# A two-layer graph network on eight graphs: both ends of the kernel in a new order

## The chip, the cores and the metric

The kernel runs on one core of a Trainium2 chip. Its time is device microseconds (us), the median of several executions. One core has TensorE (PE, matrix products into the PSUM banks), VectorE (DVE), ScalarE (ACT), GpSimd (POOL), the issuing engine SyncE (SP), and 16 DMA engines that bring data from device memory into the on-chip buffer. Each engine works through its own list of instructions in order and waits on semaphores for the others.

## The reference

Eight graphs (batches) of 1024 nodes with 256 features; `adj` is a dense 1024 x 1024 matrix that is mostly zero. All values are fp32. Cut to what matters:

```python
Xw = X @ Wv + bv
sj, si = Xw @ aw[:d, 0], Xw @ aw[d:, 0]
e = leaky_relu(sj[:, None, :] + si[:, :, None] + ab[0], 0.2)
alpha = A * exp(e)
transition = alpha / (sum(alpha, axis=-1) + 1e-12)
H = X @ Wk[0] + T @ X @ Wk[1] + T @ T @ X @ Wk[2] + sum(bk)     # T is transition: two hops
x1 = layernorm(x + relu(H))
q, k = split(x1 @ W_qk.T);  v = x1 @ W_v.T
w = softmax(sum(q @ k.T / 8 * adj, axis=-1))                    # over the 1024 nodes
out = layernorm(x1 + w * v)
```

## The kernel before, in words

**Numbers in two parts.** Every fp32 operand of TensorE is split into a rounded `_hi` part (a copy on ScalarE) and a residual `_lo` (a subtraction on GpSimd or VectorE). A product is three matrix products (`mm3`, lines 860 to 862): hi by hi, hi by lo, lo by hi.

**Stages of one batch.** (1) `xw2`: eight tiles of X by Wk[2] with six columns for the logits (L860 to L862, 262 columns), from `xt_hi` and `xt_lo`. ScalarE and VectorE make `y_cat` of it (L471, L666), and `si_rows` (L897) spreads one row over the partitions. (2) VectorE makes the weights of the edges in 16 units of 128 x 512 (`alpha_unit`, L676); ScalarE rounds each (`a_hi`, L482), GpSimd takes the residual (`a_lo`, L366). (3) `xw10`: eight tiles of X by Wk[1] and Wk[0]. (4) Hop 1 (`hop1_tile`, L909 to L911): eight row tiles of 24 products each, turn about into the two banks `hop0` and `hop1`. After a tile VectorE takes the row sum, its inverse and the new features out of the bank (`row_sum`, `row_inverse`, `z_tile`); the tile after next waits for that, since it has the same bank. (5) Hop 2, the same with `z_cat`; then h, ReLU, the residual, and the first layer norm (`moments`, GpSimd's power `norm_scale`, `normalise_x1`). (6) `x1_transpose` (L954) in four groups, its hi and lo parts, `qk_half` twice, the eight `v_tile`, and 16 score units (L1010, L1011 on PE, L706 on VectorE, against tiles of `adj` in `stage`). (7) The softmax, the second norm and the output.

**The pipeline.** `run_slots` runs ten slots. Slot s does stages 1 to 3 of batch s (`front`), hop 1 to the scores of batch s - 1 (`back`) and the end of batch s - 2 (`tail`). Slot 0 has only a front, slot 1 front and back, slots 2 to 7 (a hardware loop) all three, slot 8 back and tail, slot 9 the tail alone. So each engine's list is written by hand; nothing reorders it.

**The start.** SP issues the parameters Wv, Wk[2], aw, bv and ab on its queue (L295 to L301), then four chunks of X (L265), five more parameter loads, and 16 units of adj. ScalarE and VectorE wait for all of the first five (`s_par_logit`, 80 counts). VectorE then forms products of Wv with aw and of bv with aw (L633, L635), some twenty small operations on them, and `w2_lo` (L655), for which the first `xw2` tile waits. Meanwhile PE runs 26 products of the identity (`WARM_UP`, L867), and GpSimd subtracts the four chunks of `xt_lo` (L406). After `y_cat`, ScalarE rounds w10 (L460), VectorE takes its residual (L794), and `xw10` starts.

**The last batch** (slot 8). The transposed x1 goes into `z_cat`, which hop 2 reads, so its copies wait until hop 2 is done; the transposes use the two hop banks. The order on PE is: hop 2, four groups of transposes around `qk_half` 0, scores 0 and 1, v 0, `qk_half` 1, then two scores and one v in turn. Slot 9 writes the output in two transfers of four tiles each.

## Time and profile before

| | us |
|---|---|
| median of 3 executions (lowest, highest) | 712.77 (706.66, 715.16) |
| the profiled execution, its own time | 716.27 |
| span of the profiled execution, first to last instruction | 714.4 |
| PE, DVE, ACT, POOL busy | 675.2, 449.3, 351.0, 384.4 |
| share of the span on the chain that ended last: PE, DVE, ACT | 87%, 5%, 3% |

The profile is one execution. A row of its timeline is an instruction (or several in a row that are alike), with start, length, engine, line, and in brackets the idle time before it and who ended that. Products on PE are pipelined: the length in a row is longer than the distance from one to the next. "Clock" is the share of TensorE's full clock, 2.4 GHz, that was granted: 1.00, or 0.50 (1.2 GHz).

### The profile page before, as it was taken

Reading aid. Unit: us, or ns where it says so; the run is one execution under the profiler, and the core shown is the slowest. Engines: PE = TensorE matmul, PEld = TensorE weight load, DVE = VectorE, ACT = ScalarE, POOL = GpSimd, SP = SyncE. Lnnn points to the kernel's source line nnn. Section 1 sums busy time; section 2 is a strip of 40 time slices with the busy share of each in tenths; the row PEclk is TensorE's granted clock in tenths of the full one; section 3 lists DMA queues with packets and bytes.
Section 4 is the critical chain, followed back from the end, with each engine's and each line's share of the span. In section 5 each row is a group of like instructions: output and inputs, shape, how many; then the busy total and the mean of one; then the engine's idle time right before and its main releaser. Section 6 shows DMA issues by size and latency. Waiting matters only on the chain.

```text
span 714.4 us, 14831 instructions
## 1 busy us (share of the span) xinstructions
PE 675.2 (95%) x4844; PEld 634.4 (89%) x4844; DVE 449.3 (63%) x1360; ACT 351.0 (49%) x829; POOL 384.4 (54%) x435
## 2 busy tenths in 40 slices
PE   4899999999999999999999999999999999999690
PEld 4789998999889998999889998999989998999570
DVE  5643676577666676576675675676764776663455
ACT  2482377253852458343862648434772538422332
POOL 4199278634774277732875267841786347633201
PEclk8699999999999999999999999999999999999786
DMA  8235523526172451726153371725335261505031
GB/s 278 98 117 146 196 60 106 190 75 233 49 233 63 162 191 50 244 73 220 59 166 128 99 237 45 248 76 171 122 107 186 73 231 50 174 3 175 1 118 59
DMA packets 64699, 94.87 MB, mean 133 GB/s; under 512 B 5408, under 2 KB 31648, under 8 KB 64672
## 3 DMA queue, kind: packets, MB, share of 16 engines
q1 hardware_dynamic: 64672, 94.52, 40.7%
q8 instruction: 15, 0.25, 0.1%
q14 instruction: 12, 0.10, 0.0%
HBM read 86.11 MB, written 8.39 MB: 132 GB/s over the span
## 4 chain that ended last, share of the span: by engine, by line
PE 87%; DVE 5%; ACT 3%; issue 2%; POOL 1%; DMA 1%; SPq 0%; ACTq 0%; POOLq 0%; DVEq 0%
PE hop L909 9%; PE hop L910 9%; PE hop L860 9%; PE hop L862 9%; PE hop L861 8%; PE hop L911 8%; PE gen L860 6%; PE gen L862 6%; PE gen L861 6%; PE hop L1010 2%; PE si_b L1010 2%; PE si_b L1011 2%; PE hop L1011 2%; PE hop L954 2%; PE misc L860 2%; PE misc L862 2%
## 5 line engine op out<-in xcount | busy, mean ns | idle before, releaser
L366 POOL TENSOR_TENSOR a_lo<-m_unit,a_hi 128x512 fp32r<-128x512 f32 x128 | 163.6, 1295 | 40.2 <-ACT a_hi L482 29.2
L909 PE MATMUL hop<-y_cat,a_hi 128*128 128x258 f32 x512 | 145.0, 283 | 1.0 <-POOL a_lo L366 1.0
L910 PE MATMUL hop<-y_cat,a_hi 128*128 128x258 f32 x512 | 145.1, 283 | 0.0
L860 PE MATMUL hop<-z_cat,a_hi 128*128 128x256 f32 x512 | 144.8, 283 | 0.0
L862 PE MATMUL hop<-z_cat,a_lo 128*128 128x256 f32 x512 | 144.1, 281 | 0.0
L861 PE MATMUL hop<-z_cat,a_hi 128*128 128x256 f32 x512 | 144.0, 281 | 0.0
L911 PE MATMUL hop<-y_cat,a_lo 128*128 128x258 f32 x512 | 143.3, 280 | 0.0
L427 POOL TENSOR_TENSOR xn<-xw,xn 128x256 f32<-128x256 f32 x64 | 47.3, 739 | 95.5 <-ACT xw L573 95.5
L911 PEld LDWEIGHTS hop<-y_cat,a_lo 128*128 128x128 f32 x512 | 97.5, 190 | 0.0
L909 PEld LDWEIGHTS hop<-y_cat,a_hi 128*128 128x128 f32 x512 | 96.1, 188 | 1.5 <-issue 1.4
L910 PEld LDWEIGHTS hop<-y_cat,a_hi 128*128 128x128 f32 x512 | 96.7, 189 | 0.0
L860 PEld LDWEIGHTS hop<-z_cat,a_hi 128*128 128x128 f32 x512 | 96.4, 188 | 0.0
L861 PEld LDWEIGHTS hop<-z_cat,a_hi 128*128 128x128 f32 x512 | 96.4, 188 | 0.0
L862 PEld LDWEIGHTS hop<-z_cat,a_lo 128*128 128x128 f32 x512 | 96.4, 188 | 0.0
L676 DVE SCALAR_TENSOR_TENSOR m_unit<-si_b,factor,m_unit 128x512 f32<-128x512 f32 x128 | 90.1, 740 | 6.6 <-DMA m_unit<-adjT_dram 6.3
L413 POOL TENSOR_TENSOR z_cat<-xw,z_cat 128x256 fp32r<-128x256 f32 x64 | 46.7, 735 | 76.5 <-ACT z_cat L542 75.4
L542 ACT CAST z_cat<-xw 128x256 fp32r<-128x256 f32 x64 | 26.1, 407 | 124.8 <-DVE xw L735 124.8
L860 PE MATMUL gen<-w_hi,xt_hi 128*128 128x512 f32 (+1 forms) x208 | 75.2, 362 | 10.0 <-DVE w_lo L655 8.8
L573 ACT ACTIVATE xw<-xw 128x256 f32<-128x256 f32 x64 | 26.6, 416 | 114.4 <-DVE xw L802 114.4
L482 ACT CAST a_hi<-m_unit 128x512 fp32r<-128x512 f32 x128 | 79.4, 634 | 2.0 <-DVE m_unit L676 2.0
L862 PE MATMUL gen<-w_hi,xt_lo 128*128 128x512 f32 (+1 forms) x208 | 72.9, 351 | 0.0
L861 PE MATMUL gen<-w_lo,xt_hi 128*128 128x512 f32 (+1 forms) x208 | 72.9, 351 | 0.0
(151 smaller groups left out, 1464.0 us busy)
## 6 DMA issues: line engine op xcount, KB each, us to landing
m_unit<-adjT_dram SPq DMA_DIRECT2D x128, 256.0 KB, 5.3
stage<-adj_dram SPq DMA_DIRECT2D x128, 256.0 KB, 4.2
stage<-xT_dram SPq DMA_DIRECT2D x32, 256.0 KB, 5.3
xn<-x_dram SPq DMA_DIRECT2D x16, 512.0 KB, 4.6
out_dram<-v_sb SPq DMA_DIRECT2D x16, 512.0 KB, 3.2
xw<-Wk_dram SPq DMA_DIRECT2D x3, 256.0 KB, 4.8
xn<-bk_dram SPq DMA_DIRECT2D x1, 384.0 KB, 6.7
xn<-Wv_dram SPq DMA_DIRECT2D x1, 256.0 KB, 2.9
```

Of the source, the lines that this page charges most:

```text
L366: TT(a_lo[:, jt, cols], m_unit[:, u % MR, :], a_hi[:, jt, cols].bitcast(F32), ALU.subtract)\
L413: TT(z_cat[:, it, D:2 * D], xw[:, it, 0:D], z_cat[:, it, 0:D].bitcast(F32), ALU.subtract)\
L427: TT(xn[:, it, :], xw[:, it, D:2 * D], xn[:, it, :], ALU.add).then_inc(res_done, 1)
L482: nc.scalar.copy(a_hi[:, jt, h * HALF:(h + 1) * HALF], m_unit[:, u % MR, :]).then_inc(a_hi_act, 1)
L676: V.scalar_tensor_tensor(m_unit[:, u % MR, :], si_b[h][:, :], factor[:, jt, 0:1], m_unit[:, u % MR, :], ALU.max, ALU.mult).then_inc(m_done, 1)
L860: mm(o, l_hi, r_hi, start=first, stop=False)
L861: mm(o, l_hi, r_lo, start=False, stop=False)
L862: return mm(o, l_lo, r_hi, start=False, stop=last)
L909: mm(o[:, 0:YL], a_hi[:, jt, rows], y_cat[:, jt, 0:YL], start=(jt == 0), stop=False)
L910: mm(o[:, 0:YL], a_hi[:, jt, rows], y_cat[:, jt, YL:2 * YL], start=False, stop=False)
L911: last = mm(o[:, 0:YL], a_lo[:, jt, rows], y_cat[:, jt, 0:YL], start=False, stop=(jt == NT - 1))
L1010: mm(score[u % 4][:, :], q_hi[:, rows], k_cat[:, cols], start=True, stop=False)
```

## The change

The arithmetic is the same; only the order, the waits, four buffers and the engine of three small pieces differ. Slots 2 to 7 keep their order on every engine.

1. **Parameters.** Wk[2], bv and ab are issued by ScalarE on a second queue. SP issues Wv and aw, then X. VectorE waits for Wv and aw alone (`s_par_u`), and for bv and ab after four of its six products (`s_par_c`). ScalarE waits for Wk[2] alone. PE's warm-up has 30 products in place of 26.
2. **Weights of xw10.** They have a semaphore of their own. ScalarE rounds them ahead of `y_cat`, and GpSimd takes the residual right behind `xt_lo`, in the place of `bias_sum`, which moves behind the eighth `a_lo` unit. The weights of stage 6 are loaded behind the twelfth unit of adj.
3. **First hop 1** (slot 1 alone). Row tiles 0 and 1, and 4 and 5, run as pairs: at each of the eight column tiles three products go to `hop0` and three to `hop1`, with a wait for that one `a_lo` unit. Before, tiles 0 and 4 each waited for eight units.
4. **Last batch** (slot 8). The transposed x1 goes to `xt_hi` and `xt_lo`, by way of the `gen` banks; its first two groups stand ahead of the last tile of hop 2. `qk_half` uses `misc`. PE's order behind hop 2 is new.
5. **The end** (slot 9). VectorE normalises the last two tiles beside ScalarE, and the output leaves in four transfers of two tiles.

The diff, cut to its core (the functions take `front` as a further argument, and the calls of slots 1 to 7 only change their indentation):

```diff
+        def x1t(front):
+            return (x1t_hi, x1t_lo) if front else (xt_hi, xt_lo)
+
+        def x1t_bank(front, i):
+            return hop[i % 2] if front else gen[i % 2]
+
+        def qk_bank(front, h):
+            return bank(U_QK[h]) if front else misc
+
+        def v_bank(front, j):
+            return bank(U_V + j) if front else gen[(2, 0, 1, 2)[j % 4]]
...
-        WARM_UP = 26
-        N_LOGIT, N_REST = 5, 5
+        WARM_UP = 30
+        N_U, N_C, N_W10, N_REST = 2, 2, 2, 3
...
-            load_weights(((wv_nat, Wv), (w2_raw, Wk[2])), s_par_logit)
-            sp.dma_start(aw_row, aw.rearrange("a o -> o a").to_broadcast([P, 2 * D])).then_inc(s_par_logit, 16)
-            sp.dma_start(bv_row, bv.rearrange("(o a) -> o a", o=1).to_broadcast([P, D])).then_inc(s_par_logit, 16)
-            sp.dma_start(ab_col[:, :], ab.rearrange("(o a) -> o a", o=1).to_broadcast([P, 1])).then_inc(s_par_logit, 16)
+            load_weights(((wv_nat, Wv),), s_par_u)
+            sp.dma_start(aw_row, aw.rearrange("a o -> o a").to_broadcast([P, 2 * D])).then_inc(s_par_u, 16)
...
-                        load_weights(((w10_raw[:, :, 0:D], Wk[1]), (w10_raw[:, :, D:2 * D], Wk[0]),
-                                      (wqk_raw, WqkT), (wvT_raw, WvT)), s_par_rest)
-                        sp.dma_start(bk_rows, bk.rearrange("(o k) d -> o (k d)", o=1).to_broadcast([P, K * D]))\
-                            .then_inc(s_par_rest, 16)
+                        load_weights(((w10_raw[:, :, 0:D], Wk[1]), (w10_raw[:, :, D:2 * D], Wk[0])), s_par_w10)
...
+                if not front and not back:
+                    for i in range(TPH):
+                        if i < 3:
+                            sp.wait_ge(out_done, nth(t, NT, 2 * i + 2))
+                        else:
+                            sp.wait_ge(last_dve, 2)
+                        pair = slice(2 * i, 2 * i + 2)
+                        sp.dma_start(out[t].rearrange("(n p) d -> p n d", p=P)[:, pair, :], v_sb[:, pair, :])\
+                            .then_inc(s_last, 16)
+                    return
...
+                    if not has_prior(f):
+                        load_weights(((wqk_raw, WqkT), (wvT_raw, WvT)), s_par_rest)
+                        sp.dma_start(bk_rows, bk.rearrange("(o k) d -> o (k d)", o=1).to_broadcast([P, K * D]))\
+                            .then_inc(s_par_rest, 16)
...
                     if not has_prior(f):
-                        bias_sum()
+                        pool.wait_ge(s_w10_hi, 1)
+                        TT(w10_lo[:, :, :], w10_raw, w10_hi[:, :, :].bitcast(F32), ALU.subtract).then_inc(s_w10_ready, 1)
...
-                    for u in range(LO_LEFT, UNITS):
+                    for u in range(LO_LEFT, NT):
+                        a_lo_unit(f, g, back, u)
+                    bias_sum()
+                    for u in range(NT, UNITS):
                         a_lo_unit(f, g, back, u)
...
-            act.wait_ge(s_par_logit, N_LOGIT * 16)
+            act.dma_start(w2_raw, Wk[2].rearrange("(c p) n -> p c n", p=P)).then_inc(s_par_w2, 16)
+            act.dma_start(bv_row, bv.rearrange("(o a) -> o a", o=1).to_broadcast([P, D])).then_inc(s_par_c, 16)
+            act.dma_start(ab_col[:, :], ab.rearrange("(o a) -> o a", o=1).to_broadcast([P, 1])).then_inc(s_par_c, 16)
+            act.wait_ge(s_par_w2, 16)
...
+                if front and not back:
+                    w10_hi_copy()
...
-                    if not back:
-                        w10_hi_copy()
...
+                    if not front and it == NT - 2:
+                        x1t_hi_copy(g, front, 0)
+                        x1t_hi_copy(g, front, 1)
...
+                else:
+                    qk_hi_copy(g, front, 0)
+                    for j in range(3):
+                        v_copy(g, front, tail, j)
+                    x1t_hi_copy(g, front, 2)
+                    x1t_hi_copy(g, front, 3)
+                    v_copy(g, front, tail, 3)
+                    qk_hi_copy(g, front, 1)
...
-            dve.wait_ge(s_par_logit, N_LOGIT * 16)
+            dve.wait_ge(s_par_u, N_U * 16)
...
+            dve.wait_ge(s_par_c, N_C * 16)
+            for a in range(2):
+                V.scalar_tensor_tensor(m_scr[:, 2, a * D:(a + 1) * D], bv_row, 1.0, aw_row[:, a * D:(a + 1) * D],
+                                       ALU.mult, ALU.mult, accum_out=c_parts[:, a:a + 1])
...
+            def normalise_last(t):
+                dve.wait_ge(shift2_done, nth(t, 2, 2))
+                for n in (NT - 2, NT - 1):
+                    V.tensor_scalar(v_sb[:, n, :], xn[:, n, :], rstd[:, n:n + 1], shift[:, n:n + 1],
+                                    ALU.mult, ALU.add).then_inc(last_dve, 1)
...
-                    if not has_prior(f):
-                        dve.wait_ge(s_w10_hi, 1)
-                        V.tensor_tensor(w10_lo[:, :, :], w10_raw, w10_hi[:, :, :].bitcast(F32), ALU.subtract)\
-                            .then_inc(s_w10_ready, 1)
...
+                        if not front and it == NT - 1:
+                            x1t_lo_part(g, front, 0)
+                            x1t_lo_part(g, front, 1)
...
+                    for n in range(TPH, NT):
+                        normalise_x1(g, n)
+                    qk_lo_part(g, front, 0)
                     score_unit(g, 0)
-                    score_unit(g, 1)
...
+                    x1t_lo_part(g, front, 2)
+                    x1t_lo_part(g, front, 3)
+                    for u in range(1, TPH):
+                        score_unit(g, u)
+                    qk_lo_part(g, front, 1)
+                    for u in range(TPH, SU):
+                        score_unit(g, u)
...
+            def hop1_pair(g, it):
+
+                for jt in range(NT):
+                    pe.wait_ge(a_lo_done, nth(g, UNITS, it // TPH * NT + jt + 1))
+                    for i in (it, it + 1):
+                        if i >= 2 and jt == 0:
+                            pe.wait_ge(z_done, nth(g, NT, i - 1))
+                        o, rows = hop[i % 2], slice(i * P, (i + 1) * P)
+                        mm(o[:, 0:YL], a_hi[:, jt, rows], y_cat[:, jt, 0:YL], start=(jt == 0), stop=False)
+                        mm(o[:, 0:YL], a_hi[:, jt, rows], y_cat[:, jt, YL:2 * YL], start=False, stop=False)
+                        last = mm(o[:, 0:YL], a_lo[:, jt, rows], y_cat[:, jt, 0:YL], start=False, stop=(jt == NT - 1))
+                        if jt == NT - 1:
+                            last.then_inc(hop_done, 1)
...
+                elif i == 0:
+                    pe.wait_ge(v_copied, nth(g - 1, NT, NT))
+                elif i >= 2:
+                    pe.wait_ge(v_copied, nth(g, NT, i))
...
+                elif not front:
+                    pe.wait_ge(qk_lo_done, nth(g, 2 * NH, 2))
...
+                    if back and not tail and it % TPH < 2:
+                        if it % TPH == 0:
+                            hop1_pair(g, it)
+                    elif back:
...
+                        if not front and it == NT - 1:
+                            x1_transpose(g, front, 0)
+                            x1_transpose(g, front, 1)
...
+                elif back:
+                    qk_half(g, front, 0)
+                    for j in range(3):
+                        v_tile(g, front, j)
+                    for u in range(TPH):
+                        score_unit(g, front, u)
+                    x1_transpose(g, front, 2)
+                    x1_transpose(g, front, 3)
+                    v_tile(g, front, 3)
+                    qk_half(g, front, 1)
+                    v_tile(g, front, 4)
+                    v_tile(g, front, 5)
+                    score_unit(g, front, 4)
+                    score_unit(g, front, 5)
+                    v_tile(g, front, 6)
+                    score_unit(g, front, 6)
+                    score_unit(g, front, 7)
+                    v_tile(g, front, 7)
+                    for u in range(NT, SU):
+                        score_unit(g, front, u)
```

Three places in the order of the engines. First GpSimd at the start (`xt_lo`, the residual of X; `a_lo`, that of the edge weights; `w_lo` on line 437, that of the weights of `xw10`). Before:

```order
L406 TENSOR_TENSOR xt_lo<-stage,xt_hi 128x2x256 x4
L388 TENSOR_TENSOR bias_row<-xn 128x256
L390 TENSOR_TENSOR bias_row<-bias_row,xn 128x256
L375 TENSOR_TENSOR y_cat<-factor,y_cat 128x8x2
L366 TENSOR_TENSOR a_lo<-m_unit,a_hi 128x512 x16
```

And now:

```order
L433 TENSOR_TENSOR xt_lo<-stage,xt_hi 128x2x256 x4
L437 TENSOR_TENSOR w_lo<-xw,w_hi 128x1024
L402 TENSOR_TENSOR y_cat<-factor,y_cat 128x8x2
L393 TENSOR_TENSOR a_lo<-m_unit,a_hi 128x512 x8
L415 TENSOR_TENSOR bias_row<-xn 128x256
L417 TENSOR_TENSOR bias_row<-bias_row,xn 128x256
L393 TENSOR_TENSOR a_lo<-m_unit,a_hi 128x512 x8
```

The two additions of the bias stand inside the `a_lo` units, and one operation of 1024 columns has their old place.

Second PE at the start of the first hop 1 (`hop0` and `hop1` are the two banks). Before, all 24 products of a tile go to one bank:

```order
L909 MATMUL hop0<-y_cat,a_hi 128x258
L910 MATMUL hop0<-y_cat,a_hi 128x258
L911 MATMUL hop0<-y_cat,a_lo 128x258
L909 MATMUL hop0<-y_cat,a_hi 128x258
L910 MATMUL hop0<-y_cat,a_hi 128x258
L911 MATMUL hop0<-y_cat,a_lo 128x258
```

And now, three by three:

```order
L966 MATMUL hop0<-y_cat,a_hi 128x258
L967 MATMUL hop0<-y_cat,a_hi 128x258
L968 MATMUL hop0<-y_cat,a_lo 128x258
L966 MATMUL hop1<-y_cat,a_hi 128x258
L967 MATMUL hop1<-y_cat,a_hi 128x258
L968 MATMUL hop1<-y_cat,a_lo 128x258
```

So both tiles of a pair end three products apart.

Third PE in the last batch around the end of hop 2 (`z_cat` holds hop 2's input, `wqk` the weights of q and k, `wv` those of v). Before, from the last product of hop 2:

```order
L862 MATMUL hop1<-z_cat,a_lo 128x256
L954 MATMUL hop0<-ident,xn 128x128 x4
L954 MATMUL hop1<-ident,xn 128x128 x4
L860 MATMUL misc<-z_cat,wqk_hi 128x512
L861 MATMUL misc<-z_cat,wqk_hi 128x512
L862 MATMUL misc<-z_cat,wqk_lo 128x512
```

And now, from the last product of the seventh tile:

```order
L919 MATMUL hop0<-z_cat,a_lo 128x256
L1029 MATMUL gen0<-ident,xn 128x128 x4
L1029 MATMUL gen1<-ident,xn 128x128 x4
L917 MATMUL hop1<-z_cat,a_hi 128x256
L918 MATMUL hop1<-z_cat,a_hi 128x256
L919 MATMUL hop1<-z_cat,a_lo 128x256
```

The first two groups of transposes stand between the seventh and the eighth tile of hop 2, and the copies out of them beside the eighth.

## Rows read from the trace of the kernel before

**Rows 1.** Stretches: length, busy PE PEld DVE ACT POOL (instructions), clock, DMA share, GB/s.
```profile
13.00:22.50 9.50, 4.04 (x18) 4.04 (x19) 6.03 (x22) 1.37 (x4) 4.49 (x5) 0.50 0.93 342
23.00:29.50 6.50, 4.84 (x37) 4.18 (x36) 4.13 (x13) 5.13 (x14) 0.23 (x1) 1.00 0.01 3
30.00:36.00 6.00, 5.35 (x13) 4.27 (x14) 6.00 (x10) 1.88 (x4) 2.36 (x2) 0.50 0.16 48
128.00:210.00 82.00, 81.84 (x599) 77.14 (x598) 54.20 (x165) 43.12 (x103) 47.45 (x53) 1.00 0.43 141
672.00:684.50 12.50, 7.82 (x25) 6.22 (x25) 4.67 (x10) 3.86 (x7) 0.00 (x0) 0.50 0.13 42
```

**Rows 2.** Chain of waits: start us, us, what; first the start, then batch 1.
```profile
2.73 6.64 DMA ab_col<-ab_dram
...
109.09 0.87 PE hop L954 x8
```

**Rows 3.** DMA issues: transfer, queue, count, KB, us from issue to landing.
```profile
xn<-aw_dram SPq DMA_DIRECT2D x1, 256.0 KB, 4.0
```

**Rows 4.** Timeline, VectorE, 10 to 29 us: start us, us, instruction, [idle before].
```profile
10.18 0.42 DVE L635 SCALAR_TENSOR_TENSOR xw<-xn 128x256 f32<-128x256 f32 x1
12.28 1.48 DVE L635 SCALAR_TENSOR_TENSOR xw<-xn 128x256 f32<-128x256 f32 x1
14.88 1.23 DVE L641 TENSOR_SCALAR u_log<-u_cols 128x2 f32<-128x2 f32 x1
...
28.24 0.49 DVE L666 SCALAR_TENSOR_TENSOR y_cat<-misc,factor,y_cat 128x256 fp32r<-128x256 f32 x1 [0.23 <-ACT y_cat L471]
```

**Rows 5.** Timeline, ScalarE and GpSimd, 9 to 16 us.
```profile
9.95 2.69 ACT L534 CAST xt_hi<-stage 128x512 fp32r<-128x512 f32 x4
...
10.65 5.44 POOL L406 TENSOR_TENSOR xt_lo<-stage,xt_hi 128x512 fp32r<-128x512 f32 x4 [9.11 <-ACT xt_hi L534]
```

**Rows 6.** Timeline, TensorE, 0 to 46 us.
```profile
1.54 8.12 PE L867 MATMUL misc<-ident 128*128 128x128 f32 x52 [1.54 <-POOL neg_half L358]
...
18.46 0.59 PE L860 MATMUL gen<-w_hi,xt_hi 128*128 128x262 f32 x1 [8.80 <-DVE w_lo L655]
...
28.79 0.65 PE L897 MATMUL si_b<-ident,factor 128*128 128x128 f32 x4 [1.52 <-DVE y_cat L666]
30.65 0.77 PE L860 MATMUL gen<-w_hi,xt_hi 128*128 128x512 f32 x1 [1.22 <-DVE w_lo L794]
...
36.92 0.40 PE L860 MATMUL gen<-w_hi,xt_hi 128*128 128x512 f32 x1
...
44.19 0.39 PE L862 MATMUL gen<-w_hi,xt_lo 128*128 128x512 f32 x1
...
45.58 0.36 PE L909 MATMUL hop<-y_cat,a_hi 128*128 128x258 f32 x1 [0.99 <-POOL a_lo L366]
```

**Rows 7.** Timeline, GpSimd, from 39 us: thirteen residual units back to back.
```profile
39.15 16.31 POOL L366 TENSOR_TENSOR a_lo<-m_unit,a_hi 128x512 fp32r<-128x512 f32 x13 [0.37 <-ACT a_hi L482]
```

**Rows 8.** Timeline, VectorE, after the first tile of hop 1.
```profile
48.71 0.22 DVE L723 SCALAR_TENSOR_TENSOR rsum<-hop,factor 128x2 f32<-128x2 f32 x1 [4.73 <-PE hop L911]
...
49.23 0.48 DVE L735 SCALAR_TENSOR_TENSOR xw<-hop,rinv,xw 128x256 f32<-128x256 f32 x1
```

**Rows 9.** Timeline, TensorE, last batch, from hop 2's end.
```profile
666.37 1.40 PE L954 MATMUL hop<-ident,xn 128*128 128x128 f32 x8
...
675.66 0.76 PE L1010 MATMUL si_b<-k_cat,q_hi 128*128 128x512 f32 x1 [3.28 <-DVE k_cat L698]
```

**Rows 10.** Timeline, VectorE, last batch.
```profile
671.13 1.38 DVE L682 TENSOR_SCALAR xn<-xn,rstd,shift 128x256 f32<-128x256 f32 x4 [0.81 <-POOL shift L384]
...
688.19 0.69 DVE L706 SCALAR_TENSOR_TENSOR stage<-hop,stage 128x512 f32<-128x512 f32 x1
...
697.04 0.69 DVE L706 SCALAR_TENSOR_TENSOR stage<-hop,stage 128x512 f32<-128x512 f32 x1
```

**Rows 11.** Timeline, ScalarE, last four output tiles.
```profile
709.05 2.07 ACT L487 ACTIVATE v_sb<-xn,shift,rstd 128x256 f32<-128x256 f32 x4 [1.33 <-POOL shift L384]
```

More of the change, by code:

```diff
@@ L501, in normalise_x1_act, with x1t_hi_copy, qk_hi_copy @@
                                          scale=rstd[:, n:n + 1]).then_inc(x1_act, 1)
-            def x1t_hi_copy(g, i):
+            def x1t_hi_copy(g, front, i):
                 act.wait_ge(x1t_done, nth(g, 4, i + 1))
-                if i == 0:
+                if i == 0 and front:
                     act.wait_ge(hop_done, nth(g, 2 * NT, 2 * NT))
-                nc.scalar.copy(x1t_hi[:, :, 256 * i:256 * i + 256],
-                               hop[i % 2][:, :].rearrange("p (c n) -> p c n", c=DC)).then_inc(x1t_hi_done, 1)
-            def qk_hi_copy(g, h):
+                nc.scalar.copy(x1t(front)[0][:, :, 256 * i:256 * i + 256],
+                               x1t_bank(front, i)[:, :].rearrange("p (c n) -> p c n", c=DC)).then_inc(x1t_hi_done, 1)
+            def qk_hi_copy(g, front, h):
                 act.wait_ge(qk_done, nth(g, NH, h + 1))
@@ L524, in v_copy @@
                     act.wait_ge(s_out[j // TPH], nth(g - 1, 16, 16))
-                nc.scalar.copy(v_sb[:, j, :], bank(U_V + j)[:, 0:D]).then_inc(v_copied, 1)
+                nc.scalar.copy(v_sb[:, j, :], v_bank(front, j)[:, 0:D]).then_inc(v_copied, 1)
             def slot(s, front, back, tail):
@@ L558, in slot @@
                     normalise_out(t, TPH + 1)
-                    normalise_out(t, NT - 2)
-                    if not back:
-                        normalise_out(t, NT - 1)
+                    if back:
+                        normalise_out(t, NT - 2)
                 if front and not back:
@@ L818, in slot @@
                         z_tile(f, it)
+                if not front and not back:
+                    normalise_last(t)
                 if not back:
                     return
-                x1t_lo_part(g, 0)
+                if front:
+                    x1t_lo_part(g, front, 0)
                 x1_stats(g, NT - 1)
@@ L988, in v_tile @@
                 for c in range(DC):
-                    last = mm3(bank(U_V + j)[:, 0:D], x1t_hi[:, c, rows], x1t_lo[:, c, rows],
+                    last = mm3(v_bank(front, j)[:, 0:D], x1t(front)[0][:, c, rows], x1t(front)[1][:, c, rows],
                                wv_hi[:, c, :], wv_lo[:, c, :], c == 0, c == DC - 1)
@@ L1000, in score_unit @@
                 elif u in (2, 3):
-                    pe.wait_ge(x1t_lo_done, nth(g, 4, u + 1))
+                    if front:
+                        pe.wait_ge(x1t_lo_done, nth(g, 4, u + 1))
+                    else:
+                        pe.wait_ge(h_done, nth(g, NT, NT - 3 + u))
                 elif u >= 4:
```

153 lines of the change are left out of this document (71 added, 82 removed).

## The prediction, made before the changed kernel ran

> **What bounds the kernel now.** I read the stretches first. In a middle slot PE is busy for 81.84 of 82 us at full clock [rows 1], and the change leaves those slots alone, so only the two ends can give anything. There the chain of waits, then the timelines of the engines, say what PE waits for. *At the start* the chain begins with the last parameter, ab, issued at 2.73 and landed 6.64 us later, at 9.37 [rows 2]. VectorE's chain runs from there to 18.41, and the first xw2 product starts at 18.46, after 8.80 us without work [rows 6]. It starts at half clock, and so does xw10 at 30.65; between them the clock was full [rows 1]. Hop 1 begins at 45.58, having waited 0.99 us for `a_lo` [rows 6]. *At the end* PE follows hop 2 with transposes at 666.37, has its first score at 675.66 after 3.28 us for the parts of q and k [rows 9], and works at half clock from 672 to 684.5 [rows 1]. The scores are VectorE's: the third starts at 688.19, the sixteenth at 697.04 [rows 10]. The last four output tiles go out after 709.05 [rows 11].
>
> **The start of VectorE's chain.** VectorE began at 9.48 and ended at 18.41: 8.9 us. One of its six products takes 0.42 us, but 1.48 while GpSimd works on `xt_lo` (10.65 to 16.09), and an operation on two columns takes 1.23 there [rows 4, 5]. So the chain is long because most of it falls under GpSimd's work, an operation of 5.44 / 4 = 1.36 us at a time. The five issues lie 0.49 us apart. aw, the third, landed 4.0 us after 1.75 [rows 3]. As the second on SP's queue it would land at 5.3 or later, and at 9.4 if it shares ab's fate. If it is there by 8, four products are done by 9.4, the other two and the copy by 10.3, the small operations by 10.6; the remaining pieces need about three gaps of GpSimd: 10.65 + 3 x 1.36 + 0.7 for `w2_lo` (the 0.69 of a 512-column operation) [rows 10] = 15.4. Gain 3.0. The ends: with everything ahead of GpSimd's work, xw2 waits for the first `xt_lo` at 12.0, gain 6.4. With nothing gained on the landings, the chain meets the new operation in `bias_sum`'s place, which at 16.31 / 13 = 1.25 us for 512 columns [rows 7] is 2.5 us for 1024: a fifth wait up to 10.65 + 5.44 + 2.5, and 1.85 us of work behind it, 20.4: a loss of 2.0. I take 3.0, nearest to the row of aw.
>
> PE's four further warm-up products at 8.12 / 26 = 0.31 us [rows 6] end at 10.9 at the latest. An idle time of 4.5 us remains, half of the one before; I let the clock be low again, so the 10.27 us from the first xw2 product to the last `y_cat` at 28.73 [rows 4] stay. If it stayed full, 18 products at 4.04 / 18 = 0.224 would come at 4.84 / 37 = 0.131 [rows 1]: another 1.7.
>
> **From the last y_cat to hop 1.** Before: 28.73 to 45.58, 16.85 us. In it lie `si_rows`, 1.22 us of waiting for the residual of w10 [rows 6], 13 products at 5.35 / 13 = 0.41 [rows 1], others at (44.19 - 36.92) / 32 = 0.227, and the 0.99 us for `a_lo`. Now the residual is GpSimd's and done long before (by about 18.6, while y ends at about 25.7); ScalarE's rounding fits in ahead of its first `y_cat`. So xw10 follows `si_rows` at once: 0.65 + 48 x 0.227 = 11.6 us. Gain 5.2. This needs the clock to hold over the one idle time of 1.52 us; before, that and the 1.22 us came together, and the clock fell. An idle time of 0.99 did not do it [rows 6]. If it falls all the same, the two waits alone are saved, about 2.4.
>
> The paired tiles start without the 0.99 us: the eighth `a_lo` comes at about 0.74 + 0.55 + 1.0 + 8 x 1.25 = 12.3 us after y, and the pair reaches it only 5 us into its work. `bias_sum` (1.4 us) on GpSimd comes behind that, with 8 us of cover until tile 4 asks for the next unit. The later loads of the qkv weights are needed a batch later.
>
> **What the pairs cost.** A tile's features leave the bank 1.0 us after its last product (48.71 to 49.71) [rows 8]. In a pair the other tile's last three products cover 3 x 81.84 / 599 = 0.4 us [rows 1], then PE stands about 0.7 us until the bank is free; before, a whole tile covered it. That happens behind each pair and, for the same reason, at the second bank of the second pair: 3 x 0.7 = 2.1 us lost. Nothing else runs on PE there.
>
> **The last batch.** The eight transposes ahead of tile 8 delay it by 0.87 us [rows 2]. Their copies run beside tile 8, so `qk_half` 0 follows hop 2 at once, and v 0 to 2 behind it. But `qk_lo` stands on VectorE behind `normalise_x1`, which before ended at 672.51 [rows 10]. That chain starts at hop 2's end: 672.5 + 0.9 - 0.3 (one x1t copy less in it) = 673.1, and 1.3 us more for q and k: scores from 674.5, only 1.1 earlier. The main gain lies behind it. PE has four scores, transposes, one v and `qk_half` 1 without another wait for q and k: 4.8 us at full clock and 9.2 at half (twice the 0.227 a product); with the wait for the x1t copies I take 7.8, to 682.3. Then the 3.2 us of q and k parts, and twelve scores on VectorE at 0.64 (before, 13 steps from 688.19 to 697.04 with waits for PE: 0.68, the instruction alone 0.61): the last ends at 693.2 in place of 697.73. Gain 4.4; 3.1 with all of PE's part at half clock, 6.1 at full.
>
> **The end.** ScalarE has two of four tiles (2.07 / 2) [rows 11], VectorE two at 1.38 / 4 = 0.34 [rows 10] beside it. A second issue of 0.45 us follows, and the last transfer is half as large. Gain 0.9, between 0.4 and 1.2.
>
> **Sum:** 3.0 + 5.2 - 2.1 + 4.4 + 0.9 = 11.4 us. The profiled execution took 716.27, so it would take 704.9 (span 703.0). The median of the three runs is 3.5 below that execution: 712.77 - 11.4 = **701.4 us**.
>
> **Rivals.**
> *A: the second queue brings nothing forward.* Before, the DMA engines were 93% busy from 13 us on [rows 1], and aw's row says nothing of two queues. If aw, bv and ab all land as ab did, VectorE starts at 9.4 and the first term is between +0.5 and -2.0 in place of 3.0: 704.9 to 706.4 us. The Trainium skill, "DMA: Bandwidth & Descriptors", section "Issuing engines are not separate DMA queues", speaks for it: DMAs from two engines share the same 16 DMA engines, and a second issuer saves only the time of issuing. By that rule the sum is this rival's. "SBUF — State Buffer", section "SBUF: two separate sides", of the Trainium skill adds that GpSimd holds the port that it shares with VectorE for a whole instruction, which would make the wait for the 1024-column operation the full one. Chance 0.28.
> *B: the clock falls before xw10.* The second term is 2.4, the time 704.2. For it: a low stretch stands at just this place [rows 1]. Chance 0.20.
> *C: the start goes as well as it can.* xw2 at 12.0 and at full clock: 6.4 + 1.7 in place of 3.0, so 696.3. Against it: it needs aw and ab both about 2 us before the times seen. Chance 0.10.
> *D: slower.* If the DMA engines serve SP's long line (X and twelve units of adj, busy until about 22.5) [rows 1] ahead of ScalarE's queue, Wk[2] lands at about 22. ScalarE waits for it ahead of its four roundings of X, so `xt_lo` and VectorE's chain both start then, and some 9 us later, at 31, xw2: 12.6 later than before in place of 3.0 earlier, 701.4 + 15.6 = 717.0. It decides the sign from a landing at about 18 on. Against it: the five small transfers are issued before SP's line has formed. Chance 0.03.
> The forecast itself has 0.39.
>
> **The numbers.** Forecast, A and B lie between 701.4 and 706.4; executions of one kernel lie up to 8.5 us apart, which shifts a median of three by some 3 us. From C to the far end of A with that: 696 to 709.5. Faster by over 2%, about what a measurement here can tell, means below 698.5: C for the most part, and a fifth of the forecast with a lucky median and the upper bounds: 0.20. Slower by over 2%, above 727, would need D and more: 0.02. Within 2%: 0.78.
>
> **What the new profile would show.** The first xw2 product near 15.4, and its idle time; a row of VectorE's start lengthened to 2 us or more if the large GpSimd operation blocks it; xw10 right behind `si_rows` with products 0.23 apart; three idle times of 0.7 us on PE in the first hop 1; in the last batch `qk_half` 0 without idle time, first score about 7 us behind hop 2's end, VectorE's scores 5 to 16 in an unbroken row. I am wrong if xw2 starts at 18 or later, if the low stretch before hop 1 stays, or if the last scores now wait for their tiles of adj.

## The result, and the profile after

| | us |
|---|---|
| before, median of 20 executions (lowest, highest) | 712.75 (706.66, 716.28) |
| after, median of 20 executions (lowest, highest) | 708.95 (706.58, 711.12) |
| ratio after / before, 95% interval | 0.9943 (0.9925, 0.9960) |
| profiled execution after: time, span | 710.3, 708.4 |

The change saves 3.8 us at the median where 11.4 were forecast. Between the two profiled executions it is 6.0 (716.27 to 710.3): the one of before lay 3.5 us above its median, the one of after 1.35.

The stretches of the profile after, in the columns of [rows 1]:

```profile
13.00:22.50 9.50, 4.81 (x25) 4.81 (x26) 5.84 (x16) 2.18 (x7) 4.00 (x3) 0.64 0.90 333
23.00:29.50 6.50, 4.91 (x35) 4.27 (x35) 5.11 (x13) 3.96 (x12) 0.62 (x2) 1.00 0.00 1
30.00:36.00 6.00, 6.00 (x28) 4.95 (x27) 6.00 (x10) 5.79 (x15) 5.10 (x5) 1.00 0.40 119
128.00:210.00 82.00, 81.56 (x596) 76.79 (x595) 54.06 (x166) 42.98 (x103) 47.17 (x54) 1.00 0.43 139
664.00:677.00 13.00, 9.32 (x55) 8.23 (x54) 6.50 (x20) 4.49 (x10) 2.63 (x4) 0.87 0.02 2
```

The half clock before hop 1 is gone (third row: 28 products in 6 us, 13 before), and the one at the end is short. Now the timeline of TensorE, which answers [rows 6, 9]:

```profile
17.69 0.58 PE L917 MATMUL gen<-w_hi,xt_hi 128*128 128x262 f32 x1 [7.77 <-DVE w_lo L697]
...
28.18 0.48 PE L917 MATMUL gen<-w_hi,xt_hi 128*128 128x512 f32 x1
...
39.18 0.28 PE L966 MATMUL hop<-y_cat,a_hi 128*128 128x258 f32 x1
...
45.87 0.39 PE L980 MATMUL hop<-y_cat,a_hi 128*128 128x258 f32 x1 [0.74 <-DVE xw L784]
...
52.90 0.39 PE L966 MATMUL hop<-y_cat,a_hi 128*128 128x258 f32 x1 [0.68 <-DVE xw L784]
...
59.28 0.39 PE L980 MATMUL hop<-y_cat,a_hi 128*128 128x258 f32 x1 [0.67 <-DVE xw L784]
...
673.81 0.76 PE L1092 MATMUL si_b<-k_cat,q_hi 128*128 128x512 f32 x1 [3.68 <-DVE k_cat L741]
```

The first xw2 product is 0.77 us earlier, hop 1 6.40. Three idle times in hop 1 follow the pairs. The last row is the first score of the last batch, behind 3.68 us without work. What held up xw2 stands in the timelines of VectorE and GpSimd:

```profile
9.64 5.06 POOL L433 TENSOR_TENSOR xt_lo<-stage,xt_hi 128x512 fp32r<-128x512 f32 x4 [8.11 <-ACT xt_hi L569]
9.83 0.15 DVE L679 COPY c_parts<-ab_col 128x1 f32<-128x1 f32 x1
10.02 1.04 DVE L681 TENSOR_SCALAR u_log<-u_cols 128x2 f32<-128x2 f32 x1
11.05 1.24 DVE L683 TENSOR_SCALAR u_log<-u_cols 128x2 f32<-128x2 f32 x1
...
14.67 2.33 POOL L437 TENSOR_TENSOR w_lo<-xw,w_hi 128x1024 fp32r<-128x1024 f32 x1
14.77 2.26 DVE L695 TENSOR_TENSOR w_lo<-u_log,w_hi 128x12 fp32r<-128x12 f32 x1
```

VectorE's products were done and the copy behind them began at 9.83; GpSimd's work had begun at 9.64. From there operations on 2 columns take 1.04 to 1.24 us, and one on 12 columns 2.26, the length of the 1024-column operation that GpSimd began 0.1 us ahead of it. The chain of waits after shows a loss that the forecast did not have, in the middle slots:

```profile
282.79 5.96 DMA stage<-adj_dram
...
288.95 0.50 DVE stage L749
...
289.71 0.39 PE hop L980
```

A tile of adj for a slot's last scores comes 5.96 us after its issue; VectorE's score waits for it, and the next hop 1 for that score. From the last `xw` of one slot's hop 1 (L784) to that of the next, a slot took 82.09 to 82.28 us before; after, 82.07 to 83.22.

### The profile page after: what moved, and what is told of

The parts are those of the page before. It is cut to its first block, busy times and chain, and to the rows that moved or that the text cites. A ratio compares the mean times of both kernels' runs of the same rounds, so it can differ in the third digit from the quotient of the medians.

```text
span 708.4 us, 14848 instructions
## 1 busy us (share of the span) xinstructions
PE 670.7 (95%) x4852; PEld 630.9 (89%) x4852; DVE 449.0 (63%) x1361; ACT 350.1 (49%) x827; POOL 386.3 (55%) x436
## 3 DMA queue, kind: packets, MB, share of 16 engines
HBM read 86.11 MB, written 8.39 MB: 133 GB/s over the span
## 4 chain that ended last, share of the span: by engine, by line
PE 82%; DVE 7%; DMA 3%; ACT 3%; issue 3%; POOL 0%; ACTq 0%; DVEq 0%; POOLq 0%; SPq 0%
PE hop L917 9%; PE hop L919 9%; PE hop L918 9%; PE hop L980 8%; PE hop L981 8%; PE hop L982 8%; PE gen L917 5%; PE gen L919 5%; PE gen L918 5%; DMA stage<-adj_dram 2%; DVE stage L749 2%; PE hop L1029 2%; PE misc L917 2%; PE misc L919 2%; PE misc L918 2%
## 5 line engine op out<-in xcount | busy, mean ns | idle before, releaser
L980 PE MATMUL hop<-y_cat,a_hi 128*128 128x258 f32 x480 | 136.5, 284 | 3.2 <-DVE stage L749 1.7
L981 PE MATMUL hop<-y_cat,a_hi 128*128 128x258 f32 x480 | 136.0, 283 | 0.0
L982 PE MATMUL hop<-y_cat,a_lo 128*128 128x258 f32 x480 | 134.3, 280 | 0.0
L980 PEld LDWEIGHTS hop<-y_cat,a_hi 128*128 128x128 f32 x480 | 90.1, 188 | 4.5 <-DVE stage L749 2.6
L982 PEld LDWEIGHTS hop<-y_cat,a_lo 128*128 128x128 f32 x480 | 91.4, 190 | 0.0
L981 PEld LDWEIGHTS hop<-y_cat,a_hi 128*128 128x128 f32 x480 | 90.6, 189 | 0.0
```

Source lines behind the costliest of these rows:

```text
L980: mm(o[:, 0:YL], a_hi[:, jt, rows], y_cat[:, jt, 0:YL], start=(jt == 0), stop=False)
L981: mm(o[:, 0:YL], a_hi[:, jt, rows], y_cat[:, jt, YL:2 * YL], start=False, stop=False)
L982: last = mm(o[:, 0:YL], a_lo[:, jt, rows], y_cat[:, jt, 0:YL], start=False, stop=(jt == NT - 1))
```

## The experiments

The runs came in four groups; the kernel before, run among them, had medians of 712.18 (e1 to e4), 713.62 (e5 to e8), 713.74 (e9 to e12) and 713.03 (e13). Ratios are against those. The kernel before was 1.4 to 1.6 us slower in the second and third group than in the first, where e4 stands, so a gain on e4 that is read across the groups is up to 0.9 us larger by the ratios than by the medians. From e4 on each kernel is the changed one with single tiles, unless it says otherwise.

### e1: before, once more

No edit.

> The kernel before, unchanged, once more. Question: was the profile of before (716.27 us, TensorE at half clock until 36.5 us, so that 41 of xw10's 48 products ran at 0.43 us) its usual run? Theory A (the clock's rise in the start differs from run to run, and the profile of before was a late one): the new profile has another instant for the rise, somewhere between 21 and 37 us, hop 1 starts correspondingly earlier than 45.58 us, and over the runs a shorter span goes with a higher mean clock: about 712.5 us at the median with runs from 707 to 716. Theory B (the profile of before was usual, profiling alone adds the 3.5 us): the rise stands at 36.5 us again, hop 1 starts at 45.6 us, and span and mean clock do not go together.

712.26 us, ratio 0.9998 (0.9976, 1.0020). TensorE in this profile:

```profile
17.64 0.59 PE L860 MATMUL gen<-w_hi,xt_hi 128*128 128x262 f32 x1 [7.24 <-DVE w_lo L655]
...
29.39 0.47 PE L860 MATMUL gen<-w_hi,xt_hi 128*128 128x512 f32 x1 [1.22 <-DVE w_lo L794]
...
41.55 0.36 PE L909 MATMUL hop<-y_cat,a_hi 128*128 128x258 f32 x1 [1.01 <-POOL a_lo L366]
```

xw10 ran at full clock, and hop 1 began 4.0 us earlier than in the other profile of the same kernel; its last batch was 1.05 us shorter too (69.18 from the last `xw` of the last hop 1 to the end, against 70.23). Of the 4.0 us, 0.8 lay ahead of xw2 (17.64 against 18.46), because ab landed 0.8 us earlier. In the 27 runs of before in this group time and mean clock go together (correlation -0.90): 710.39 us at a clock of 0.984, 716.39 at 0.972. The profile of before, 716.27 at 0.970, was at that end. Theory A holds.

### e2: the start alone; e3: the last batch alone

e2 is before with items 1 and 2 of the change (single tiles, old end), e3 before with items 4 and 5.

> The kernel before with the start of the change alone (two queues for the parameters, split waits, w10_hi and w10_lo early, the bias sum after eight a_lo units), hop 1 of the first batch in single tiles, the old last batch. Theory A: hop 1 starts at 40.2 us in the profile (the eighth a_lo unit is then the last to come) in place of 45.58, worth 5.4 us against a late draw of before but only some 2 to 3 us against its usual run: 709.5 to 711 us at the median. Theory B (before's profile was usual and the middle slots give nothing back): the whole 5.4 us stands in the median, 707.3 us. Theory C (an earlier start makes the middle slots wait for adj tiles, 2.4 us in the profile of the changed kernel): hop 1 ends 5 us earlier, yet by the last slot no more than 3 us are left.

710.48 us, ratio 0.9964 (0.9944, 0.9984); hop 1 at 40.43. Theory A's range; and its middle slots lost 2.4 us in the profile (the slowest of the twelve executions), as C said. The 5.4 us of theory B are not there.

> The kernel before with the last batch of the change alone (x1 transposed ahead of hop 2's last tile, v tiles early, the last tiles normalised on VectorE, out in pairs). From the mark of the last z of slot 7 (562.08 us in before, 561.10 in the changed kernel) to the end the two profiles differ by 5.0 us, near the 5.3 that the prediction's terms D and E gave. Theory A: 707.7 us at the median, and the slots in between as in before. Theory B (the last batch gains less on its own, since only an earlier start lets it meet its adj tiles in time): 710 us or more.

709.67 us, ratio 0.9947 (0.9926, 0.9968). From the last hop 1 to the end 65.90 us, 3.3 less than in e1, 4.3 less than in the profile of before. Neither figure was met: the 5.0 were read against a profile whose last batch stood at half clock for 13.7 us; in e1 it was 6.8.

### e4: single tiles in place of the pairs

```diff
-                    if back and not tail and it % TPH < 2:
-                        if it % TPH == 0:
-                            hop1_pair(g, it)
-                    elif back:
+                    if back:
```

> The changed kernel without the pairs: in the first batch's hop 1 each tile runs alone, behind one wait for eight a_lo units, as in before; all else as changed. Theory A (a pair leaves TensorE waiting for VectorE's division three times, 1.02, 0.96 and 0.95 us from product to product where 0.12 is usual): hop 1 starts 1.0 us later (40.2 us, behind the eighth a_lo unit) but its last z comes at 63.8 instead of 65.76 us, so 707.0 us at the median, 1.9 us less than the changed kernel. Theory B (the pairs hide the wait for the a_lo units as they were meant to, and single tiles wait for the second eight units as long as the pairs stall): 709 to 710 us, and the last z at 65.5 us or later.

706.93 us, ratio 0.9912 (0.9883, 0.9941). Hop 1 starts at 40.64, and its last `xw` is at 64.40 (65.76 with pairs). Theory A: the pairs cost 2.0 us net. A stall costs some 0.95 us (the account of the prediction has the working), where the idle time reads 0.7.

### e5: GpSimd's residual of w10 later

```diff
                         pool.wait_ge(s_w10_hi, 1)
+                        pool.wait_ge(s_w2_ready, 1)
```

> The changed kernel in single tiles (run e4), and GpSimd's residual of w10 (1024 columns, 2.33 us at 14.67) waits until the residual of w2 is written. Theory A (VectorE's w_lo, 12 elements, took 2.26 us from 14.77 only because GpSimd's operation was running): that row falls to about 0.17 us, the first xw2 product starts at 15.6 instead of 17.6 us, hop 1 at 38.6 to 39.0 instead of 40.6, and the median is 1.6 to 2.0 us below e4's 706.93: 705.1. Theory B (the row is long for another reason, or the residual now holds up the first logits instead): xw2 at 17.6, or at 15.6 with hop 1 still at 40 or later; 706.5 to 707.

704.93 us, ratio 0.9876 (0.9851, 0.9902). VectorE's timeline:

```profile
13.95 0.91 DVE L695 CAST w_hi<-u_log 128x12 fp32r<-128x12 f32 x1
14.89 0.17 DVE L696 TENSOR_TENSOR w_lo<-u_log,w_hi 128x12 fp32r<-128x12 f32 x1
14.98 0.68 DVE L698 TENSOR_TENSOR w_lo<-xw,w_hi 128x512 fp32r<-128x512 f32 x1
```

The same 12 columns take 0.17 us instead of 2.26; xw2 starts at 15.72, hop 1 at 38.32. Theory A. The prediction had xw2 at 15.4 with this operation out of the way.

### e6: q and k ahead of the normalisation

```diff
+                    qk_lo_part(g, front, 0)
                     for n in range(TPH, NT):
                         normalise_x1(g, n)
-                    qk_lo_part(g, front, 0)
                     score_unit(g, 0)
```

> The changed kernel in single tiles (run e4), and in the last batch VectorE makes the residuals of q and k (first half) ahead of the normalisation of x1's last four tiles instead of behind it. In e4's profile q's rounding is ready at 664.4 and k's at 666.2 us, VectorE waits from 665.4 to 666.8 for GpSimd's shift, normalises until 668.1, and score 0 starts at 669.62 after 3.68 us of idle TensorE. Theory A (the order on VectorE sets the first score, as the prediction's bound of term D had it): score 0 at about 667.0, the transposes at 669 instead of 672.1, no half clock around 671, the last score 2.5 to 3 us earlier, median 704.2. Theory B (the first score isn't what the end waits for: twelve scores on VectorE behind the second half of q and k take the gain back): the transposes come earlier but the last score less than 1 us earlier, 706.2 to 706.9.

702.53 us, ratio 0.9842 (0.9816, 0.9869).

```profile
668.72 0.47 PE L1078 MATMUL si_b<-k_cat,q_hi 128*128 128x512 f32 x1 [1.13 <-DVE k_cat L741]
```

The first score comes 4.60 us behind VectorE's read of hop 2's last tile (L850), against 7.15 in e4, and the last score 21.15 behind it, against 24.98. With 1.13 us of idle time in place of 3.68 the clock stays full until 687.3. Theory A, with 1.7 us more than it said.

### e7: before with a longer warm-up

```diff
-        WARM_UP = 26
+        WARM_UP = 56
```

> The kernel before with 56 warm-up products in place of 26, nothing else: TensorE has work until 15 to 17 us instead of 10.4. In three profiles of that start the idle time of 7.2 to 8.8 us was followed by half clock, and the rise came at 21.1, 32.4 or 36.6 us, hop 1 at 41.55, 43.05 or 45.58. Theory A (the clock that the idle time brings down is what the start of before varies by, and what the changed kernel's term from the last y_cat to hop 1 took for its own gain): the clock stays full or rises by 22 us at the latest in the profile, hop 1 at 40 to 41.6 us, the median 2 to 3 us lower than 712.2 (709.7) and fewer slow runs. Theory B (the spread of before has another cause): the median stays at 712.2 with the same spread.

711.18 us, ratio 0.9960 (0.9939, 0.9981).

```profile
17.79 0.39 PE L860 MATMUL gen<-w_hi,xt_hi 128*128 128x262 f32 x1 [1.05 <-DVE w_lo L655]
...
26.13 0.65 PE L897 MATMUL si_b<-ident,factor 128*128 128x128 f32 x4 [1.52 <-DVE y_cat L666]
28.00 0.77 PE L860 MATMUL gen<-w_hi,xt_hi 128*128 128x512 f32 x1 [1.22 <-DVE w_lo L794]
```

Half right: the median lies 2.4 us below its group's 713.62, as A said, but the executions lie as far apart as those of before (708.4 to 715.5), as B said. xw2 now ran at full clock and y was done 1.6 us earlier than in e3, 1.4 than in e1. But the clock fell at 27.1, behind the waits of 1.52 and 1.22 us, as it had at 29.8 in before; hop 1 came at 42.94, later than A said. Of four profiles with the old start, three show a fall at these two waits; of the eleven in which the 1.22 is gone (the changed kernel, e2, e4 to e6, e8 to e13) none does.

### e8: all parameters on one queue

```diff
             sp.dma_start(aw_row, aw.rearrange("a o -> o a").to_broadcast([P, 2 * D])).then_inc(s_par_u, 16)
+            load_weights(((w2_raw, Wk[2]),), s_par_w2)
+            sp.dma_start(bv_row, ...).then_inc(s_par_c, 16)
+            sp.dma_start(ab_col[:, :], ...).then_inc(s_par_c, 16)
...
-            act.dma_start(w2_raw, ...).then_inc(s_par_w2, 16)
-            act.dma_start(bv_row, ...).then_inc(s_par_c, 16)
-            act.dma_start(ab_col[:, :], ...).then_inc(s_par_c, 16)
```

> The changed kernel in single tiles (run e4), with all parameters issued on SP's queue in the order Wv, aw, Wk[2], bv, ab, and the split waits as they are. Theory A (the second queue saves SP three issues of 0.46 us each, so X's first chunk lands 1 us earlier, and with it all of GpSimd's work on the residuals of X moves up): X's first chunk lands at about 9.9 instead of 8.9 us, GpSimd's residuals end at 15.7 instead of 14.7, xw2 starts at 18.6 instead of 17.6, 707.9 us at the median. Theory B (the split waits do it all, whoever issues): xw2 at 17.6 to 17.8, 706.9. Theory C (the landings of aw and ab don't care for the queue, and a later X leaves VectorE's chain free of GpSimd): xw2 at 16.5 or earlier, 706.

699.41 us, ratio 0.9795 (0.9766, 0.9824): 7.5 us below e4 and better than any of the three theories. VectorE and GpSimd:

```profile
8.75 0.17 DVE L681 TENSOR_SCALAR u_log<-u_cols 128x2 f32<-128x2 f32 x1
...
8.89 0.16 DVE L683 TENSOR_SCALAR u_log<-u_cols 128x2 f32<-128x2 f32 x1
...
9.11 5.51 POOL L436 TENSOR_TENSOR xt_lo<-stage,xt_hi 128x512 fp32r<-128x512 f32 x4 [7.57 <-ACT xt_hi L569]
...
10.45 1.18 DVE L695 TENSOR_TENSOR w_lo<-u_log,w_hi 128x12 fp32r<-128x12 f32 x1
```

aw lands at 4.91 and ab at 7.85, against 7.15 and 9.12 after the change. So the operations on 2 columns are done before GpSimd starts (0.16 to 0.17 each), only two on 12 columns take 0.90 and 1.18 beside it, xw2 starts at 12.29 behind 1.71 us of idle time, and the clock stays full from 5.9 us until 664.7. X's first chunk, issued at 3.20 instead of 1.75, landed at 8.39, earlier than after the change (8.92) and not later, as theories A and C had it. The DMA engines between 4 and 6 us, when VectorE still waited for aw after the change; first that kernel:

```profile
4.00:6.00 2.00, 2.00 (x18) 2.00 (x17) 0.00 (x0) 0.62 (x1) 0.00 (x0) 1.00 0.33 125
```

in e4:

```profile
4.00:6.00 2.00, 2.00 (x15) 2.00 (x14) 0.00 (x0) 0.62 (x1) 0.00 (x0) 1.00 0.69 141
```

and in e8:

```profile
4.00:6.00 2.00, 2.00 (x12) 2.00 (x11) 0.98 (x5) 0.00 (x0) 0.00 (x0) 1.00 0.72 227
```

With all three transfers on the second queue fewer bytes came in this stretch: 125 to 142 GB/s (after, e2, e4 to e6, e11), against 217 to 227 in e8, e9 and e12. The busy share explains nothing: it reads 0.33 after the change and 0.69 in e4, with the same start and aw as late.

### e10 and e13: what on the second queue does it

e10 is e8 with bv and ab on ScalarE's queue, e13 e8 with Wk[2] alone there.

> Run e8 with bv and ab alone issued on ScalarE's queue (0.75 and 1.25 us), Wv, aw and Wk[2] on SP's. With two queues aw landed at 7.0 to 7.5 us (issued at 1.24), with one at 4.91 to 5.73, and between 4 and 6 us the DMA engines were 33% busy in the changed kernel, 72% in e8. Theory A (two broadcasts of a row to all partitions, aw on the one queue and bv on the other, hinder each other): aw still lands at 7 or later, VectorE's chain ends behind GpSimd's start, xw2 at 16 or later, 705 to 707 us. Theory B (Wk[2] on the other queue went ahead of aw): aw lands at 5.0 to 5.7, bv and ab by 7, the first chunk of X at 7.5, xw2 at 12.3 or earlier, 698.5 to 699.5 us.

706.16 us, ratio 0.9897 (0.9877, 0.9917): aw lands at 7.81, xw2 starts at 17.90, as theory A said. But Wv, a plain load ahead of aw on SP's queue, came late as well. In e10:

```profile
xn<-Wv_dram SPq DMA_DIRECT2D x1, 256.0 KB, 4.7
```

and in e8:

```profile
xn<-Wv_dram SPq DMA_DIRECT2D x1, 256.0 KB, 2.8
```

So it is not only two broadcasts that hinder each other. No run has bv or ab alone on the second queue.

> Run e8 (one queue, single tiles) with Wk[2] alone issued on ScalarE's queue at 0.75 us; the three broadcasts aw, bv and ab stay on SP's, in a row. With bv and ab on ScalarE's queue (e10) aw landed at 7.81, with all three on it at 7.0 to 7.5, on one queue at 4.9 to 5.1. Theory A (two broadcasts at the same time on two queues hinder each other; a transfer without one doesn't matter): aw lands at 5.0 to 5.6, ab by 7.7, xw2 starts at 12.3 or earlier, 699 us. Theory B (any transfer on a second queue holds up the first one): aw lands at 6.5 or later, VectorE's chain ends under GpSimd's work, xw2 at 15 or later, 704 to 707 us.

699.01 us, ratio 0.9797 (0.9780, 0.9814): aw lands at 5.32, xw2 starts at 12.25. Theory A. (Between 4 and 6 us 160 GB/s came in here, less than the 184 of e10, where aw was late, so that figure alone doesn't tell the two apart either.) The rows of aw's transfer, time from issue (1.24 us) to landing; after the change:

```profile
xn<-aw_dram SPq DMA_DIRECT2D x1, 256.0 KB, 5.9
```

in e10:

```profile
xn<-aw_dram SPq DMA_DIRECT2D x1, 256.0 KB, 6.6
```

and in e13:

```profile
xn<-aw_dram SPq DMA_DIRECT2D x1, 256.0 KB, 4.1
```

### e11: GpSimd held

```diff
                         pool.wait_ge(xt_hi_done, nth(f, XC, c + 1))
+                        if not has_prior(f) and c == 0:
+                            pool.wait_ge(s_w2_ready, 1)
```

> The changed kernel in single tiles with two queues (run e4); GpSimd begins its residuals of X only when VectorE has written the residual of w2. In e4 and the changed kernel VectorE's small operations (2 to 12 columns) take 0.9 to 2.3 us each beside GpSimd's, in e8, where they end before GpSimd starts, 0.15 to 0.17. Theory A (xw2 is late because VectorE's small operations wait for GpSimd's large ones, not because the parameters are late): VectorE's chain from 9.1 us ends at 11.8, the first residual of X at 13.2, xw2 starts at 13.2 instead of 17.6 with the parameters landing as in e4, and the median is 3.5 to 4.5 us lower than 706.93: 702.9. Theory B (the landings set it): xw2 at 17 or later, or the late residuals of X hold xw2's later tiles back by as much: 706 to 707.5.

701.79 us, ratio 0.9834 (0.9810, 0.9859), with two queues and aw at 7.14 as in e4.

```profile
10.62 0.16 DVE L696 CAST w_hi<-u_log 128x12 fp32r<-128x12 f32 x1
10.81 0.17 DVE L697 TENSOR_TENSOR w_lo<-u_log,w_hi 128x12 fp32r<-128x12 f32 x1
10.90 0.68 DVE L699 TENSOR_TENSOR w_lo<-xw,w_hi 128x512 fp32r<-128x512 f32 x1
11.74 5.01 POOL L435 TENSOR_TENSOR xt_lo<-stage,xt_hi 128x512 fp32r<-128x512 f32 x4 [10.20 <-DVE w_lo L699]
```

xw2 starts at 13.16, as theory A said: starting GpSimd 2.1 us later brings xw2 4.4 us forward.

### e9 and e12: what adds up

e9 is e8 with e6's edit; e12 the changed kernel, pairs included, with e8's edit.

> Runs e8 and e6 together: all parameters on SP's queue in the order Wv, aw, Wk[2], bv, ab with the split waits; hop 1 in single tiles; in the last batch the residuals of q and k ahead of the normalisation of x1. The two edits lie at opposite ends of the program. Theory A (they add up): e6 gained 4.4 us on e4's median (706.93 to 702.53) and e8 7.5 us (to 699.41), so 695.0 us, xw2 at 12.3 and score 0 about 4.6 us behind hop 2's last product. Theory B (an earlier start gives part of its gain back in the middle slots, whose last adj tiles are late in the first two or three slots of e5, e6 and e8): 696.5 to 698.

**695.47 us, ratio 0.9743 (0.9721, 0.9765)**, the best version: xw2 at 12.07, first score 4.60 us behind VectorE's read of hop 2's last tile. By the medians the two gains add up, as theory A said (695.0); by the ratios the sum would be 0.9726, inside the interval. Its middle slots lost only 0.2 us, so theory B was not put to the test. Its stretch of the last batch shows the clock full where [rows 1] had 0.50:

```profile
655.00:667.00 12.00, 10.01 (x63) 8.59 (x62) 8.30 (x27) 6.44 (x14) 1.95 (x3) 1.00 0.18 61
```

> The changed kernel as it is, pairs included, with its parameters on SP's queue in the order Wv, aw, Wk[2], bv, ab; one edit against it. Theory A (the second queue is what the changed kernel lost of its start, whatever follows): xw2 at 12.3 instead of 17.7, hop 1 at 32.2 or so, its three stalls of 0.95 us as before, so 2 us above e8: 701.4 us. Theory B (hop 1 is bound by GpSimd's a_lo units now, so the pairs cover more than they cost): 699.4 us or less.

701.19 us, ratio 0.9831 (0.9808, 0.9854). Theory A: with the second queue taken out of it, the changed kernel takes what was forecast for it. That is no confirmation of the sum: the start then gives 5.4 us against e1 where 3.0 were forecast, which makes up for what other terms lacked. With xw2 at 12.20 and at full clock this run has the start of rival C, and for that the prediction gave 696.3: the rest of its sum was some 5 us too large.

## Why the prediction was wrong, step by step

| term | forecast | between the profiles | what decided |
|---|---|---|---|
| start of VectorE's chain | +3.0 | +0.77 | GpSimd's start at 9.64, and the 2.26 us row |
| last y_cat to hop 1 | +5.2 | +5.4 | 2.6 against e1 |
| pairs | -2.1 | -3.0 | 0.95 a stall, not 0.7 |
| middle slots | 0 | -2.6 | late tiles of adj |
| scores of the last batch | +4.4 | +4.5 | 30.47 to 25.14 us from hop 2's last tile to the last score, less 0.87 for the transposes |
| the end | +0.9 | +0.7 | 17.36 to 16.62 us |
| sum | 11.4 | 6.0 | |

(The first two leave 0.25 us between them, from xw2's start to the last `y_cat`, which the table leaves out.)

**The step that failed first** is the overlap of VectorE's chain with GpSimd: "the small operations by 10.6; the remaining pieces need about three gaps of GpSimd: 10.65 + 3 x 1.36". Its condition on aw held: aw landed at 7.15, ahead of 8, four products were done by 8.7 and the copy behind the last two by 9.98, though bv and ab came only at 9.12. All of that is earlier than forecast (9.4 and 10.3). But the prediction kept GpSimd's start at the 10.65 of the profile of before. GpSimd began at 9.64, ahead of the small operations, so that nearly all of them were under its work: five long rows of VectorE, the last of 2.26 us beside the 1024-column operation, and xw2 at 17.69 instead of 15.4. That 10.65 was a late one; in the other profiles of the old start GpSimd began at 9.28 (e3), 9.81 (e1) and 9.92 (e7). In e3:

```profile
9.28 5.47 POOL L431 TENSOR_TENSOR xt_lo<-stage,xt_hi 128x512 fp32r<-128x512 f32 x4 [7.75 <-ACT xt_hi L559]
```

So the margin on which the term rested (10.6 against 10.65) was far smaller than what GpSimd's start varies by. e11 and e8 show the step from both sides: with the landings as they were and GpSimd held, xw2 starts at 13.16; with aw and ab earlier, at 12.29. In e1's and e3's profiles xw2 started at 17.64 and 17.13, so against a usual start the term is nothing.

Rival A came nearest. aw did not even come earlier (5.73 before, 7.15 after), and the wait for the 1024-column operation is the one that the prediction named in its bound of -2.0. But VectorE's products began at 7.26, not at 9.4 as A has it; the time that A gave to late parameters went to GpSimd's operations. A's range is also mis-added: with +0.5 to -2.0 in place of 3.0 it is 703.9 to 706.4, not 704.9 to 706.4. (B's 2.4 should be 1.22 + 0.99 = 2.2.)

The Trainium skill, "DMA: Bandwidth & Descriptors", section "Issuing engines are not separate DMA queues", says that a second issuer saves only the time of issuing. The trace goes further: with Wk[2] there next to nothing is lost (e13: aw 0.4 us later than in e8, the kernel no slower), with a broadcast there aw comes 2 to 3 us later (the changed kernel, e10). The measurement decides. With what the Trainium skill, "SBUF — State Buffer", section "SBUF: two separate sides", says of the port held for a whole instruction, the trace agrees: 2.26 us for 12 columns beside an operation of 2.33, and 0.17 without it (e5).

**The base of the sum was the second fault.** All terms were priced in one execution at 716.27 us, and their sum was taken from a median of 712.77. e1's profile, 5.4 us shorter than that execution, shows what set it apart: mostly more half clock in the start and the last batch, and the second and the last batch's term counted getting rid of it as gains. That both came out as forecast between the two profiles is therefore in part luck. Against e1, y to hop 1 gains 2.6 (14.02 us from `si_rows` to hop 1, 11.41 after) and the scores 3.4 (29.41 to 25.14, less 0.87). Taken from 716.27, the sum would have given 704.9 for a profiled execution that took 710.3.

**The pairs** were named in the right places and number. The size came from an idle time (0.67 to 0.74 us measured), but that counts from the end of a row of 0.28 us, where in a stream the next product starts after 0.12: from product to product it was 1.02, 0.96 and 0.95 us, and 0.22 to the next one. Together that is some 0.95 us lost a stall, against 0.7.

**The clause "the change leaves those slots alone, so only the two ends can give anything"** was the third fault, though the change is not shown to cause the loss. Over the first fourteen profiles (98 slots), a slot takes 82.09 us within 0.04 in all 41 slots whose last three tiles of adj landed within 4.8 us of issue; where one took 5.7 us or more (9 slots), from nothing (2 of them) to 1.13 us more; the 48 between lost up to 0.64. The sum over a profile goes from 0 to 3.0 us: 3.0 and 2.4 in the changed kernel and e2, but 0.2 in e4 and e9 and nothing in e10, though in those three the first hop 1 ended earlier than in the changed kernel. So it differs from run to run; what makes the tiles late in one and not in another is open, and so is how much a usual execution loses by it. No run removed these waits.

**The last batch** went in the order that was predicted: `qk_half` 0 behind hop 2 at once, the first score 7.15 us behind the read of its last tile, scores 5 to 16 in one row but for a wait of 0.33 us. e6 shows that the order that the prediction named as its bound, q and k behind the normalisation, cost 3.8 us up to the last score.

## What to carry to other kernels

Put the data that is waited for first at the head of one queue, and look in the new profile at when it lands, not at when it is issued. Where short operations of VectorE stand against long ones of GpSimd, a start some 1 us earlier or later decides over 5 us: let the short chain finish first, by a wait if need be (e11). A saving of half clock is worth what the usual run has of it: take it from several profiles, or set the sum against the time of the very execution that it was read from.

## What the runs showed of the hardware

- A row broadcast to all partitions from device memory (aw, 256 KB) took 3.5 to 4.1 us from issue to landing with the other broadcasts behind it on the same queue, and 5.7 to 6.6 with a broadcast on a second queue (5.7 in e4). In e10 a plain load of 256 KB (Wv) ahead of it took 4.7 in place of 2.8. Why the queues hinder each other is not shown.
- The same kernel's clock differs between executions: with the old start TensorE was last at half clock in the start until 21.05, 33.95, 32.42 and 36.59 us in four profiles (e1, e7 with the longer warm-up, e3 and before). Over 27 executions of before the time went with the mean clock, from 710.39 us at 0.984 to 716.39 at 0.972.
- With 1.71 us of idle time between warm-up and xw2 (e8), or 3.16 (e11), the clock stayed full; with 7.4 (e4) it fell at 15.5 us and came back at 22.3.
